# One more wait on the queue of input transfers of an eight-core graph network kernel: SyncE issues graph Y's loads only after the third adjacency tile of graph X has landed

## The chip, the cores and the metric

The kernel runs on the 8 NeuronCores of one Trainium2 chip, one copy a core, with no traffic between the cores. There are 16 graphs, two for each core, called X and Y here; every core reads its own two graphs and its own copy of the weights from the chip's memory. The metric is the device time of one execution in microseconds (us), that of the slowest core. TensorE is called PE in the profile, VectorE DVE, ScalarE ACT, GpSimd POOL and SyncE SP.

## What is computed

Four graph layers follow one another, each with a residual and a layer norm over the 128 channels. A graph has 512 nodes; `adj` is 512x512 and `x` is 512x128, all in f32. Cut to what matters:

```
x = LN(x + relu( D A' D x K0 ))           # A' = adj with ones on its diagonal, D from its row sums
h = x
for i in range(4):                        # GRU layers
    m = adj^T (h W_i)
    h = GRU_i(m, h)
x = LN(x + h)
x = LN(x + softmax-attention(x, edges where adj > 0) (x W_pre))
x = LN(x + D3 adj D3 x W3 + bias)
```

The first layer needs the row sums of the adjacency (its degrees), the adjacency itself turned by 128x128 transposes, `x` and `K0`.

## The kernel before

Each engine has its own list of instructions, written out by hand, and waits on semaphores. The adjacency of a graph lies in four row tiles of 128x512 (`a_raw_x` and `a_raw_y`, 256 KB each, tiles 0 to 3). X runs ahead of Y: X's first layer is worked off while Y's data arrives, and the eight GRU steps then alternate, X0 Y0 X1 Y1 and so on.

**SyncE** issues all transfers, in one queue (lines 213 to 231): the four adjacency tiles of X, X's node features (`x0`, which the profile calls `x_x`), `k0`; then the four adjacency tiles of Y, Y's features (`x_y`), `w1t`, the first layer's `wiht` and `whht`, the biases `bih` and `bhh`, the other layers' `wiht` and `whht`, and six small weights. No instruction among these waits for anything. Each transfer has its own semaphore; that of X's tile t is `a_in[X][t]`, raised by 16 when the tile has landed. HT is 2 and X is 0, so `a_in[X][HT]` is the semaphore of X's third tile, tile 2.

**PE** runs, in this order: a few dummy matmuls (`keep_awake`, line 447), the transposes of X's tiles 0 and 1 (`turn_adj`, line 255, with `keep_awake` between), those of tiles 2 and 3, the first layer's aggregation of X (lines 341 and 348), its linear part (line 323), the transposes of Y's four tiles (line 255 again, into `b_r`, `b_z`, `b_xn`, `b_hn`), the first half of Y's aggregation (line 341), the transposes of X's result (`b_t`, line 369), and then the first GRU aggregation of X (line 385), from which on the cores run alike.

**ACT** forms the degrees of X and of Y (`a_hi`, line 569), one tile after another, and copies turned pieces out of PSUM (`at_copy`, line 575). Its order is: X's degrees and copies, `x0_rooted(X)`, `degree(Y, 0)` to `degree(Y, 3)`, the four `at_copy(Y, k)`, `split_wh(0)` (line 586, needs `whht`), `first_hT(X)` (line 600).

**DVE** picks the diagonal of a tile (`loop_sum`, line 785). Y's tiles 0 and 1 are picked after X's scaling and ahead of the copy of X's aggregation (`l0_agg_copy(X, 0)`, line 828); tiles 2 and 3 are picked between X's two layer-norm halves (line 774). The biases are summed at line 868.

**POOL** scales Y's features with `scaled(Y, 0)` (`xs_y`, line 1218, needs `x_y`) and only after that runs `inverse_std("l0", X, 0)` (`rstd_x`, line 1190), which X's layer norm waits for.

Of the kernel before, what the change touches and what calls it, by code (L numbers as in the profile page):

```python
# [31 lines left out]
X, Y = 0, 1  # L32
# [4 lines left out]
def gnn_kernel(nc, x_in, adj_in, mask_in, k0_in, w1t_in, wiht_in, whht_in, bih_in, bhh_in,  # L37
               wpre_in, wpret_in, avec_in, w3_in, bias3_in, out):
    _, _, NT, C = x_in.shape
    N = NT * P  # L40
    L = w1t_in.shape[1]
    G = 3 * C
    STEPS = 2 * L
    HT = NT // 2
    HN = N // 2

    with ExitStack() as ctx:
# [9 lines left out]
        def sem(name):  # L57
            return ctx.enter_context(nc.semaphore(name))
# [77 lines left out]
        a_in = [[sem(f"a_in_{s}{t}") for t in range(NT)] for s in "xy"]  # L136
# [74 lines left out]
        @block.sync  # L211
        def _(sp):
            for s in GRAPHS:
                for t in range(NT):
                    sp.dma_start(a_raw[s][:, t, :], adj_in[s, :, t, :]).then_inc(a_in[s][t], 16)
                sp.dma_start(x0[s][:], x_in[s]).then_inc(x_in_sem[s], 16)
                if s == X:
                    sp.dma_start(k0[:], k0_in).then_inc(k0_loaded, 16)
            sp.dma_start(w1t[:], w1t_in).then_inc(w1_loaded, 16)
            for ls in (slice(0, 1), slice(1, L)):  # L220
                rest = min(ls.start, 1)
                sp.dma_start(wiht[:, ls, :], wiht_in[:, ls, :]).then_inc(wi_loaded[rest], 16)
                sp.dma_start(whht[:, ls, :], whht_in[:, ls, :]).then_inc(wh_loaded[rest], 16)
                if rest == 0:
                    for dst, src in ((bih[:], bih_in), (bhh[:], bhh_in)):
                        sp.dma_start(dst, src).then_inc(b_loaded, 16)
            for dst, src in ((wpret[:], wpret_in), (avec[:], avec_in), (wpre[:], wpre_in), (w3[:], w3_in),
                             (nmask[:], mask_in), (bias3[:], bias3_in.to_broadcast([P, C]))):
                sp.dma_start(dst, src).then_inc(post_loaded, 16)
            for s in GRAPHS:  # L230
                for h in HALVES:

                    if s == Y and h == 1:
                        sp.wait_ge(last_out_ready, 1)
                    else:
                        sp.wait_ge(out_ready[s], h + 1)
                    ts = slice(h * HT, (h + 1) * HT)
                    sp.dma_start(out[s, :, ts, :], xo[s][:, ts, :]).then_inc(out_stored, 16)
            sp.wait_ge(out_stored, 16 * len(GRAPHS) * len(HALVES))
# [1100 lines left out]
```

## Time and profile before

| what | us |
|---|---|
| time, median of 3 runs (lowest, highest) | 126.75 (126.37, 126.87) |
| the profiled execution: span of its slowest core, core 2 | 124.8 |
| the profiled execution: spans of the eight cores | 122.4 to 124.8 |
| core 2: PE busy, share of the span | 113.6 (91%) |
| core 2: DVE busy | 90.3 (72%) |
| core 2: ACT busy | 69.4 (56%) |
| core 2: POOL busy | 55.0 (44%) |
| core 2: HBM read | 4.80 MB |

A span runs from a core's first to its last instruction; the device time holds some start and end beside it. The profile gives no device time of its own for the profiled execution, so that execution's own time is known only as its span: the median of the runs lies 126.75 - 124.8 = 1.95 us above it. The input transfers fill the first 20 us of the span and leave the DMA engines idle after that until the output at its end; this case is about those 20 us.

### The profile page before, as it was taken

What the parts mean: (1) busy time and instruction counts of PE and PEld (TensorE: products, weight loads), DVE (VectorE), ACT (ScalarE), POOL (GpSimd) and SP (SyncE); (2) the same over time, 40 slices, a digit from 0 to 9 for tenths busy, and PEclk for the clock granted to TensorE, in tenths of its full rate; (3) what the DMA queues carried; (4) which work ended last, traced back from release to release, by engine and by line L of the source; (5) the groups of instructions that cost most, each with busy time, mean ns of one, the idle gap of its engine ahead of it and who ended that gap; (6) DMA issues with size and microseconds to landing.
All of it is one profiled execution on the core that took longest, in us unless ns stands there. A gap on an engine that the chain in (4) does not pass through costs nothing.

```text
span 124.8 us, 1812 instructions; the slowest of 8 cores (122.4 to 124.8 us)
## 1 busy us (share of the span) xinstructions
PE 113.6 (91%) x556; PEld 91.6 (73%) x556; DVE 90.3 (72%) x276; ACT 69.4 (56%) x141; POOL 55.0 (44%) x76
## 2 busy tenths in 40 slices
PE   5699989999999999999999999999999689999920
PEld 4488978488857878788788888888866478798810
DVE  0145598636993697999968748487999869698881
ACT  4272956652586557567475545654429979412261
POOL 3032286996246457065938120400592622612251
PEclk9999999999999999999999999999999999999997
DMA  3899982000000000000000000000000000000013
GB/s 87 219 278 288 332 290 53 0 0 3 0 0 0 5 0 0 0 0 0 0 3 5 0 0 0 0 0 0 0 3 5 0 0 0 0 0 0 0 45 126
DMA packets 4041, 5.43 MB, mean 44 GB/s; under 512 B 960, under 2 KB 2368, under 8 KB 4032
## 3 DMA queue, kind: packets, MB, share of 16 engines
q1 hardware_dynamic: 4032, 5.33, 14.3%
q8 instruction: 4, 0.07, 0.2%
q14 instruction: 5, 0.04, 0.1%
HBM read 4.80 MB, written 0.52 MB: 43 GB/s over the span
## 4 chain that ended last, share of the span: by engine, by line
PE 72%; DVE 14%; issue 5%; DMA 4%; POOL 3%; POOLq 1%; ACT 0%; DVEq 0%
PE b_u L385 6%; PE b_u L377 4%; PE b_u L376 4%; PE b_u L375 4%; DMA a_raw_x<-in_adj 4%; PE b_t L369 3%; PE b_lin L447 3%; PE b_r L376 3%; PE b_r L375 3%; PE b_r L377 3%; PE b_z L375 3%; PE b_z L377 3%; PE b_z L376 3%; DVE att_x L966 2%; PE b_agg L271 2%
## 5 line engine op out<-in xcount | busy, mean ns | idle before, releaser
L1190 POOL TENSOR_TENSOR rstd_x<-ve_x,exps 128x2 f32<-128x2 f32 x8 | 6.0, 745 | 14.6 <-DVE ve_x L761 8.7
L638 ACT ACTIVATE uT_hi<-b_u 128x512 fp32r<-128x512 f32 x8 | 4.8, 598 | 10.5 <-PE b_u L377 7.8
L1236 POOL TENSOR_TENSOR hT_lo_y<-hT_y,hT_hi_y 128x512 fp32r<-128x512 f32 x4 | 5.2, 1309 | 12.2 <-ACT hT_hi_y L606 8.8
L653 ACT ACTIVATE rg<-b_r,half_b 128x512 f32<-128x512 f32 x8 | 5.5, 690 | 7.7 <-PE b_r L377 7.7
L1190 POOL TENSOR_TENSOR rstd_y<-ve_y,exps 128x2 f32<-128x2 f32 x8 | 5.6, 704 | 9.2 <-DVE ve_y L761 3.2
L658 ACT ACTIVATE zg<-b_z,half_b 128x512 f32<-128x512 f32 x8 | 5.5, 689 | 5.8 <-PE b_z L377 5.8
L447 PE MATMUL b_lin<-ones,ident 128*128 128x256 f32 x16 | 7.0, 588 | 1.4 <-POOL exps L1147 1.4
L894 DVE SCALAR_TENSOR_TENSOR rg<-rg,hb 128x512 f32<-128x512 f32 x8 | 5.5, 693 | 3.0 <-ACT rg L653 3.0
L1228 POOL TENSOR_TENSOR wh_lo<-whht,wh_hi 128x384 fp32r<-128x384 f32 x4 | 4.2, 1055 | 7.1 <-ACT wh_hi L586 7.1
L1236 POOL TENSOR_TENSOR hT_lo_x<-hT_x,hT_hi_x 128x512 fp32r<-128x512 f32 x4 | 5.1, 1286 | 4.5 <-ACT hT_hi_x L606 4.5
L910 DVE SCALAR_TENSOR_TENSOR ng<-zg,ng 128x512 f32<-128x512 f32 x8 | 6.1, 761 | 1.0 <-ACT ng L663 0.6
L663 ACT ACTIVATE ng<-rg,bih 128x512 f32<-128x512 f32 x8 | 5.8, 725 | 1.7 <-DVE rg L899 1.4
L447 PEld LDWEIGHTS b_lin<-ones,ident 128*128 128x128 f32 x16 | 4.6, 313 | 2.1 <-POOL exps L1147 1.4
L647 ACT ACTIVATE hb<-b_hn,bhh 128x512 f32<-128x512 f32 x8 | 5.5, 683 | 0.5 <-PE b_hn L377 0.4
L899 DVE TENSOR_TENSOR rg<-b_xn,rg 128x512 f32<-128x512 f32 x8 | 5.5, 690 | 0.2
L883 DVE TENSOR_TENSOR uT_lo<-b_u,uT_hi 128x512 fp32r<-128x512 f32 x6 | 4.1, 686 | 2.1 <-ACT uT_hi L638 2.1
L1223 POOL TENSOR_TENSOR a_lo_y<-a_raw_y,a_hi_y 128x512 fp32r<-128x512 f32 x4 | 5.6, 1404 | 0.0
L785 DVE CUSTOM_DVE_ANT_0 picked<-a_raw_x,ident 128x128 f32<-128x128 f32 x4 | 1.3, 338 | 5.8 <-DMA a_raw_x<-in_adj 5.8
L375 PE MATMUL b_u<-a_hi_y,hn_hi_y 128*128 128x512 f32 x12 | 5.0, 414 | 0.0
L375 PE MATMUL b_u<-a_hi_x,hn_hi_x 128*128 128x512 f32 x12 | 5.0, 414 | 0.0
L377 PE MATMUL b_u<-a_hi_x,hn_lo_x 128*128 128x512 f32 x12 | 4.8, 396 | 0.0
L377 PE MATMUL b_u<-a_hi_y,hn_lo_y 128*128 128x512 f32 x12 | 4.7, 395 | 0.0
(341 smaller groups left out, 380.0 us busy)
## 6 DMA issues: line engine op xcount, KB each, us to landing
a_raw_x<-in_adj SPq DMA_DIRECT2D x4, 256.0 KB, 4.9
a_raw_y<-in_adj SPq DMA_DIRECT2D x4, 256.0 KB, 8.1
wiht<-in_wiht SPq DMA_DIRECT2D x1, 576.0 KB, 9.0
whht<-in_whht SPq DMA_DIRECT2D x1, 576.0 KB, 9.9
x_x<-in_x SPq DMA_DIRECT2D x1, 256.0 KB, 5.4
x_y<-in_x SPq DMA_DIRECT2D x1, 256.0 KB, 8.4
w1t<-in_w1t SPq DMA_DIRECT2D x1, 256.0 KB, 8.5
out<-xo_x SPq DMA_DIRECT2D x2, 128.0 KB, 1.9
```

The source lines that it names most:

```text
L375: nc.tensor.matmul(bank[:], w_hi, m_hi, start=start, stop=False)
L376: nc.tensor.matmul(bank[:], w_hi, m_lo, start=False, stop=False)
L377: return nc.tensor.matmul(bank[:], w_lo, m_hi, start=False, stop=stop)
L385: end = nc.tensor.matmul(b_u[:], x1[s][:, t, :], a_raw[s][:, t, :], start=(t == 0), stop=(t == NT - 1))
L447: nc.tensor.matmul(b_lin[:, 0:HN], ident[:], ones[:, 0:1].to_broadcast([P, HN]), start=True, stop=True)
L647: nc.scalar.activation(hb[:], b_hn[:], ACT.Identity, bias=bhh[:, layer, 2:3], scale=0.5)
L653: nc.scalar.activation(rg[:], b_r[:], ACT.Tanh, bias=half_b[:, layer, 0:1], scale=0.25)\
L663: nc.scalar.activation(ng[:], rg[:], ACT.Tanh, bias=bih[:, layer, 2:3], scale=0.5)\
L910: w = tick(nc.vector.scalar_tensor_tensor(ng[:], zg[:], 1.0, ng[:], ALU.subtract, ALU.mult))
L1190: nc.gpsimd.tensor_tensor(rstd[s][:, ts], ve[s][:, ts], exps[:, NT:NT + HT], ALU.pow)\
L1223: nc.gpsimd.tensor_tensor(a_lo[s][:, t, :], a_raw[s][:, t, :], a_hi[s][:, t, :].bitcast(F32), ALU.subtract).then_inc(a_lo_ready[s], 1)
L1236: nc.gpsimd.tensor_tensor(hT_lo[s][:], hT[s][:], hT_hi[s][:].bitcast(F32), ALU.subtract)\
```

## The change

SyncE's loop over the two graphs gets one wait ahead of Y's first transfer. Nothing else changes: the same transfers in the same order, and the other engines' lists are the same.

```diff
         @block.sync
         def _(sp):
             for s in GRAPHS:
+                if s == Y:
+
+                    sp.wait_ge(a_in[X][HT], 16)
                 for t in range(NT):
                     sp.dma_start(a_raw[s][:, t, :], adj_in[s, :, t, :]).then_inc(a_in[s][t], 16)
                 sp.dma_start(x0[s][:], x_in[s]).then_inc(x_in_sem[s], 16)
```

Behind this wait stand, on SyncE, the four adjacency tiles of Y, `x_y` and every weight but `k0`. Ahead of it stand X's four tiles, `x_x` and `k0`.

## Rows read from the trace of the kernel before

**Rows 1.** Span and mean granted PE clock of the cores
```profile
core: us from the first to the last instruction, mean granted TensorE clock
core 0: 123.0 us, clock 0.989
core 1: 122.5 us, clock 0.988
core 2: 124.8 us, clock 0.995
...
core 6: 122.9 us, clock 0.988
core 7: 123.6 us, clock 0.995
```

**Rows 2.** Core 2, chain that ended last: start us, us, what
```profile
0.79 4.56 DMA a_raw_x<-in_adj
...
7.37 1.71 PE b_lin L447 x4
...
21.44 3.44 PE b_u L385 x8
```

**Rows 3.** Core 2, SyncE in time: start us, us, issue
```profile
0.79 1.81 SPq L215 DMA_DIRECT2D a_raw_x<-in_adj  x4
...
3.59 2.17 SPq L215 DMA_DIRECT2D a_raw_y<-in_adj  x4
5.80 0.57 SPq L216 DMA_DIRECT2D x_y<-in_x  x1
...
7.59 0.60 SPq L223 DMA_DIRECT2D whht<-in_whht  x1
```

**Rows 4.** Core 2, landing times of a_raw_x, then of a_raw_y
```profile
DMA to landing us min/median/max: 4.6/4.9/5.2
...
DMA to landing us min/median/max: 6.0/8.1/8.3
```

**Rows 5.** Core 2, DMA issues: KB, us to landing
```profile
x_y<-in_x SPq DMA_DIRECT2D x1, 256.0 KB, 8.4
...
whht<-in_whht SPq DMA_DIRECT2D x1, 192.0 KB, 8.5
```

**Rows 6.** Core 2, users of the delayed data in time; brackets: idle before, releaser
```profile
15.54 0.61 ACT L569 ACTIVATE a_hi_y<-a_raw_y 128x512 fp32r<-128x512 f32 x1
...
17.37 0.76 POOL L1218 TENSOR_TENSOR xs_y<-x_y,d_y 128x128 f32<-128x128 f32 x2
...
17.46 0.60 ACT L575 ACTIVATE at_y<-b_r 128x512 f32<-128x512 f32 x1 [1.21 <-PE b_z L255]
...
19.78 0.54 ACT L586 ACTIVATE wh_hi<-whht 128x384 fp32r<-128x384 f32 x1
```

**Rows 7.** Core 7, chain that ended last, X's third tile
```profile
1.69 6.80 DMA a_raw_x<-in_adj
```

**Rows 8.** Core 7, the same instructions and issues in time
```profile
3.57 2.61 SPq L215 DMA_DIRECT2D a_raw_y<-in_adj  x4
...
6.23 0.69 SPq L216 DMA_DIRECT2D x_y<-in_x  x1
...
8.54 0.44 PE L255 MATMUL b_xn<-ident,a_raw_x 128*128 128x128 f32 x2 [1.32 <-DMA a_raw_x<-in_adj]
...
16.17 0.76 POOL L1218 TENSOR_TENSOR xs_y<-x_y,d_y 128x128 f32<-128x128 f32 x2
16.25 0.60 ACT L575 ACTIVATE at_y<-b_r 128x512 f32<-128x512 f32 x1 [1.22 <-PE b_z L255]
...
18.66 0.60 DVE L774 TENSOR_SCALAR x_x<-y_x,moments_x,rstd_x 128x128 f32<-128x128 f32 x2 [0.16 <-POOL rstd_x L1190]
...
19.52 0.47 PEld L369 LDWEIGHTS b_t<-ident,x_x 128*128 128x128 f32 x4
```

**Rows 9.** Core 7, DMA issues: KB, us to landing
```profile
x_x<-in_x SPq DMA_DIRECT2D x1, 256.0 KB, 7.3
...
x_y<-in_x SPq DMA_DIRECT2D x1, 256.0 KB, 9.8
```

**Rows 10.** Core 7, busy by stretches; the last three columns: granted clock, DMA share, GB/s
```profile
1.60:1.80 0.20, 0.20 (x1) 0.20 (x2) 0.00 (x0) 0.20 (x1) 0.20 (x1) 1.00 0.03 10
...
0.00:8.70 8.70, 5.96 (x19) 4.34 (x20) 1.55 (x7) 3.51 (x7) 2.20 (x12) 1.00 0.73 160
...
5.00:6.00 1.00, 1.00 (x6) 0.86 (x5) 0.30 (x2) 0.72 (x2) 0.00 (x0) 1.00 0.55 57
```

**Rows 11.** Core 6, the same columns
```profile
5.00:6.00 1.00, 0.74 (x4) 0.34 (x3) 0.27 (x2) 0.35 (x2) 0.00 (x0) 1.00 0.83 221
```

**Rows 12.** Core 2, PE transposes of X's tiles 0 and 1, then of tile 3: ns min/median/max
```profile
L255 PE MATMUL b_z<-ident,a_raw_x x4: 421/421/421, 5.9 to 6.9; 128*128 128x128 f32 x4
...
L255 PE MATMUL b_hn<-ident,a_raw_x x2: 272/272/272, 11.3 to 11.4; 128*128 128x128 f32 x2
```

## The prediction

> **What bounds the kernel now.** I read the list of cores first, since the time is that of the slowest. The spans differ by up to 2.3 us, and core 2 stands alone at 124.8 us; the next is core 7 at 123.6 [rows 1]. Then I read the chain of waits of core 2 in its first 25 us. It starts with the wait for X's first adjacency tile, which lands 4.56 us after its issue at 0.79 us, so at 5.35 us, and from there on the chain is PE without a gap until the GRU steps: X's transposes, dummy matmuls, the first layer. PE reaches the first GRU aggregation (line 385) at 21.44 us [rows 2], and from there to the end core 2 takes 124.8 - 21.44 = 103.4 us. So what this change can touch is the moment at which a core reaches line 385. Core 2 is late for two reasons, both ahead of Y: its first tile is late, and PE then runs at half pace. Its transposes of tiles 0 and 1 take 421 ns each, those of tile 3, from 11.3 us on, 272 ns [rows 12]; two dummy calls between them take 1.71 us [rows 2]. PE had sat idle just ahead of the first tile. The granted clock reads 1.00 throughout, so the durations, not that column, show the two levels (1.2 and 2.4 GHz).
>
> Core 7 is bound otherwise. There X's third tile is the late one: issued at 1.69, landed at 8.49 us [rows 7], and PE sits idle for 1.32 us until it comes [rows 8]. This is a wait that the change might be thought to shorten.
>
> **What the change adds.** One wait on SyncE costs nothing on that engine itself; what counts is when the transfers behind it are issued. Before, Y's first issue stands at 3.59 us on core 2 [rows 3] and at 3.57 us on core 7 [rows 8]. After, it stands where X's third tile has landed.
>
> Core 2: the third tile is issued about 2/4 of 1.81 us behind 0.79, at 1.7 us [rows 3], and lands some 5.0 us later (between the median 4.9 and the longest 5.2) [rows 4], at 6.7 us. Y's issues and all behind them move by 6.7 - 3.6 = 3.1 us.
>
> Core 7: the third tile lands at 8.5 us [rows 7], so they move by 8.5 - 3.6 = 4.9 us.
>
> **How much later does Y land?** No trace shows it, so I bound it from both sides. Lower end: the transfers of one queue are worked off in order, so an early issue buys nothing while X's bytes are still moving. X's six transfers are 5 x 262 + 66 = 1376 thousand bytes. On core 7, 8.7 us at a mean of 160 GB/s are 1392 thousand bytes [rows 10]: before, Y's bytes start to move at about 8.6 us whatever the issue time. After, they can start about 1.0 us behind the issue (first issue at 0.79 us, first packets just before 1.80 us [rows 3, 10]), at 9.5 us. This bubble costs 9.5 - 8.6 = 0.9 us on core 7; that is the lower end for core 7, since the wait moves no packet of Y forward. Upper end: every landing moves with its issue, 4.9 us on core 7 and 3.1 us on core 2. A middle value: Y's tiles behave after an empty queue as X's did after theirs. I take the lower end as the likeliest, because the queue ahead of Y is almost never empty and the bytes are what takes the time.
>
> One rule bears on the bubble. A transfer's semaphore is full only when its slowest DMA engine is done; on core 7, X's third tile took 6.80 us although the queue ahead of it held only two tiles [rows 7]. The Trainium skill says so in "DMA: Bandwidth & Descriptors", section "Why a DMA increments its semaphore by 16 and not by 1": the engines of one DMA finish independently and the semaphore counts them. 
>
> **Who waits for it, core 2.** Y's last adjacency tile is issued at about 3.59 + 3/4 x 2.17 = 5.3 us and lands 8.3 us later, at 13.6 us [rows 3, 4]. ACT takes it at 15.54 us and then sits idle for 1.21 us until its copy at 17.46 us [rows 6], so it may land 1.9 + 1.2 = 3.1 us later for nothing. `x_y` lands at 5.80 + 8.4 = 14.2 us [rows 3, 5]; POOL takes it at 17.37 us [rows 6]: 3.2 us of cover. The first layer's `whht` lands at 7.59 + 8.5 = 16.1 us [rows 3, 5] and is used at 19.78 us [rows 6]: 3.7 us. Even the upper end, 3.1 us, fits under all three. So the change costs core 2 nothing. It gives it nothing either: PE on core 2 never waits for X's tiles 1 to 3, and the first tile has its delay before Y's first issue could matter (Y is issued at 3.59 us, and its first packet could move 1.0 us later). **Core 2: 124.8 us, plus 0.**
>
> **Who waits for it, core 7.** Here the cover is thin. Y's last tile: issued at 3.57 + 3/4 x 2.61 = 5.5 us [rows 8]; ACT has 1.22 us of idle time behind the degrees [rows 8]. `x_y` is the tight one: it lands at 6.23 + 9.8 = 16.03 us, and POOL takes it at 16.17 us [rows 8, 9], 0.14 us later. Behind it on POOL stands `rstd_x`, then X's layer norm on DVE, which ends at 18.66 + 0.60 = 19.26 us; PE starts to use it at 19.52 us [rows 8], 0.26 us later. So a delay D of `x_y` costs core 7 D - 0.4 us. Lower end: 0.9 - 0.4 = 0.5 us, 123.6 + 0.5 = 124.1 us. Middle value: `x_y` is issued five issues of 0.45 us behind 8.5, so its own issue starts at about 10.3 us, and it takes what X's features took, 7.3 us [rows 9]: 17.6 us, D = 1.6, 1.2 us, 124.8 us, level with core 2. Upper end: D = 4.9, cost 4.5, 128.1 us. Core 7 becomes the slowest core from D = 1.6 us on. If X's tile came earlier for the change, up to the 1.32 us of PE's idle time would be given back; I count 0 of it.
>
> **The sum** goes by the profiled execution: the slowest core stays core 2 with 124.8 + 0 us, and with the 1.95 us that the median of the runs lies above that span, 126.8 us. Its own range is 126.2 to 127.4, the spread of the runs and 0.5%.
>
> **Rivals.**
>
> *Y becomes the bound on the cores whose third tile is late (slower).* Mechanism: SyncE's wait delays `x_y` and Y's tiles on a core like core 7; POOL stands at `xs_y`, and `rstd_x`, X's layer norm and PE behind it wait. It decides from D = 1.6 us. For it speaks the 0.14 us of cover and the rule above; against it, that bytes and not issues limit the stream, and that core 7 has 1.2 us to spare against core 2. With half of the upper end, D = 2.5, core 7 ends at 123.6 + 2.1 = 125.7, the time is 127.7 us; at the upper end 128.1 + 1.95 = 130.0 us. PE's new idle time may cost more than itself: core 2 shows a PE that ran at half pace after idle time [rows 12]. I put this rival at 127.9 us.
>
> *X's data comes sooner (faster).* Mechanism: without Y in the queues, X's tiles meet less traffic. For it: on core 7 the stream falls to 57 GB/s between 5 and 6 us [rows 10], just as Y's issues run. Against it: Y's bytes do not move then (1376 thousand come first), and core 6 has 221 GB/s in the same microsecond [rows 11]. To pay, it must also speed up core 2's first tile. If core 2's delay vanished and core 7 lost its 1.32 us, core 6's 122.9 us would be the slowest: 124.9 us. A smaller gain gives 125.5 to 126.1.
> The Trainium skill, "HBM Reference", section "Specifications (TRN2)", says that two cores share a domain of 716 GB/s. By that rule less traffic would help only near that limit; if 6 and 7 are such a pair, their 57 + 221 = 278 GB/s are far below it, so the trace gives this rival no support there.
>
> *The change does nothing*, because the third tile has landed when SyncE gets there, is excluded: SyncE gets there at 3.6 us and the tile lands at 6.7 us or later.
>
> **Chances and range.** Core 2 stays the bound: 0.53, 126.8 us. Y becomes the bound: 0.32, 127.9 us, from 127.4 to 130.0. X sooner: 0.15, 124.9 to 126.1. About 0.5% (0.63 us) is what a measurement of this kernel can tell from no change. Faster by more than that 0.15, within it 0.53, slower 0.32. The range runs from 125.7 to 128.7 us: it leaves out some 0.08 below and 0.1 above.
>
> **What would show each step.** (1) SyncE's issues of Y start at 6.5 to 8.5 us, and their landing times are shorter than the 8.1 us median of before. (2) The stream shows a dip of about 1 us behind X's bytes, and Y's landings move by about 1 us, not by 3 to 5. (3) The slowest core still has a late first tile and slow transposes, and reaches line 385 at about 21.4 us. (4) On late cores POOL's `xs_y` has new idle time that ends with `x_y`; more than 1.6 us there, or idle time of PE ahead of Y's transposes, would make the forecast wrong on the slow side. (5) PE's wait for X's third tile of 1.3 us on core 7 is unchanged; if it is gone, or if the first tile lands earlier on every core, it is wrong on the fast side.

## The result, and the profile after

The changed kernel takes 128.58 us (127.40 to 128.67, 4 runs) against 126.81 us (126.37 to 127.11, 4 runs) of the kernel before on the same chip: the ratio is 1.0192, with an interval of 1.0142 to 1.0241. The forecast of 126.8 us was wrong; the rival "Y becomes the bound" has the right side and the right size. Some executions of these kernels are slower at a lower clock, and every ratio and table here leaves them out. The profiled execution took 128.55 us, 1.75 us more than its longest span. All line numbers behind the wait are 3 higher than before.

Spans and clocks of the profiled execution, which answer to [rows 1]:

```profile
core: us from the first to the last instruction, mean granted TensorE clock
core 0: 122.7 us, clock 0.987
core 1: 125.5 us, clock 0.992
core 2: 126.8 us, clock 0.982
core 3: 122.5 us, clock 0.992
core 4: 123.1 us, clock 0.986
core 5: 125.9 us, clock 0.996
core 6: 124.9 us, clock 0.995
core 7: 122.2 us, clock 0.985
```

Two groups stand apart: cores 1, 2, 5 and 6 take 124.9 to 126.8 us, cores 0, 3, 4 and 7 122.2 to 123.1. Each of the pairs 0/1, 2/3, 4/5, 6/7 has one of either kind. The first thing to ask is what the four have in common, and it is the third tile of X. The chain of waits of core 2, to set beside [rows 2] and [rows 7] (start us, us, what):

```profile
1.70 6.22 DMA a_raw_x<-in_adj
8.31 6.84 DMA a_raw_y<-in_adj
...
23.63 3.44 PE b_u L388 x8
```

Before, the chain held one transfer and then PE all the way. Now the third tile lands at 1.70 + 6.22 = 7.92 us, SyncE is released, and the chain goes on through Y's second tile, issued at 8.31 and landed at 15.15 us. The same on core 2 in time (start us, us, engine, line; brackets: idle before, and what ended it):

```profile
7.94 1.75 SPq L218 DMA_DIRECT2D a_raw_y<-in_adj  x4
...
14.14 0.29 DVE L788 CUSTOM_DVE_ANT_0 picked<-a_raw_y,ident 128x128 f32<-128x128 f32 x1 [2.50 <-DMA a_raw_y<-in_adj]
...
15.17 0.29 DVE L788 CUSTOM_DVE_ANT_0 picked<-a_raw_y,ident 128x128 f32<-128x128 f32 x1 [0.73 <-DMA a_raw_y<-in_adj]
...
15.39 0.42 DVE L831 COPY agg_x<-b_u 128x256 f32<-128x256 f32 x1
...
15.96 0.78 PE L326 MATMUL b_agg<-k,agg_x 128*128 128x128 f32 x4 [2.07 <-DVE agg_x L831]
...
16.24 0.71 POOL L1177 TENSOR_TENSOR deg_y<-deg_y,exps 128x2 f32<-128x2 f32 x1 [5.00 <-DVE deg_y L797]
...
18.24 0.76 POOL L1221 TENSOR_TENSOR xs_y<-x_y,d_y 128x128 f32<-128x128 f32 x2
```

DVE stands for 2.50 + 0.73 us at the picks of Y's tiles 0 and 1. Behind them in its list is the copy of X's own aggregation, `agg_x`, and PE stands idle for 2.07 us until that copy is made. So X's first layer waits for Y's data. POOL takes `xs_y` at 18.24 us, behind Y's degrees; it does not wait for `x_y`, which landed at 9.74 + 7.4 = 17.1 us:

```profile
9.74 0.94 SPq L219 DMA_DIRECT2D x_y<-in_x  x1
```

```profile
x_y<-in_x SPq DMA_DIRECT2D x1, 256.0 KB, 7.4
```

Core 1 shows the same row with 2.23 us, here with the start of its first GRU aggregation from its chain of waits:

```profile
15.76 0.68 PE L326 MATMUL b_agg<-k,agg_x 128*128 128x128 f32 x4 [2.23 <-DVE agg_x L831]
```

```profile
21.84 3.43 PE b_u L388 x8
```

In the kernel before, core 7, a core with a late third tile as well, the same three steps (second pick, copy, first matmul) follow one another without any wait for Y:

```profile
12.33 0.28 DVE L785 CUSTOM_DVE_ANT_0 picked<-a_raw_y,ident 128x128 f32<-128x128 f32 x1
...
13.60 0.42 DVE L828 COPY agg_x<-b_u 128x256 f32<-128x256 f32 x1 [0.98 <-PE b_u L341]
...
14.29 0.61 PE L323 MATMUL b_agg<-k,agg_x 128*128 128x128 f32 x4
```

Why the tiles come so late is in the stream. Core 2 and its neighbour core 3, microsecond by microsecond (busy time and instructions of PE, PEld, DVE, ACT, POOL; the last three columns are the granted clock, the busy share of the DMA engines and GB/s):

```profile
8.00:9.00 1.00, 1.00 (x7) 0.95 (x8) 0.58 (x5) 1.00 (x3) 0.21 (x1) 1.00 0.76 271
9.00:10.00 1.00, 1.00 (x9) 0.86 (x8) 0.78 (x7) 0.41 (x3) 0.27 (x1) 1.00 0.02 6
10.00:11.00 1.00, 1.00 (x10) 0.97 (x9) 0.96 (x5) 1.00 (x3) 0.61 (x2) 1.00 0.60 57
11.00:12.00 1.00, 1.00 (x8) 0.90 (x7) 0.65 (x3) 0.80 (x3) 0.24 (x1) 1.00 0.74 76
12.00:13.00 1.00, 1.00 (x7) 0.90 (x6) 0.00 (x0) 0.04 (x1) 0.00 (x0) 1.00 0.73 115
...
17.00:18.00 1.00, 1.00 (x6) 1.00 (x5) 0.97 (x7) 0.17 (x2) 0.88 (x2) 0.50 0.96 317
```

```profile
10.00:11.00 1.00, 1.00 (x6) 0.90 (x5) 0.64 (x5) 0.87 (x3) 0.02 (x1) 1.00 1.03 348
11.00:12.00 1.00, 1.00 (x9) 0.92 (x8) 0.59 (x3) 1.00 (x5) 0.00 (x0) 1.00 0.98 332
12.00:13.00 1.00, 1.00 (x12) 1.00 (x11) 0.69 (x3) 0.70 (x3) 0.61 (x1) 1.00 1.03 371
```

Core 2's stream is empty from 9 to 10 us (6 GB/s), about the bubble that the prediction drew. What it did not draw is the three microseconds behind it, at 57, 76 and 115 GB/s, while core 3, whose third tile had come early and whose Y had been issued at 6.00 us, moves 348, 332 and 371 GB/s. The busy share tells that this is not only a lack of work: core 2's DMA engines are busy for 0.60 of the microsecond and move 57 GB/s, core 3's for 1.03 and move 348, so a busy engine on core 2 moves 95 against 338, three and a half times less.

So slow a stretch does not need an empty queue: core 7 before moves 57 GB/s at a busy share of 0.55 from 5 to 6 us [rows 10], with all of X and the first tiles of Y already issued. What the change takes from a late core is the fast stretch between two slow ones. In the kernel before the late cores move 318 to 403 GB/s in each microsecond from 8 to 11 us, and with these bytes come X's last and Y's first tiles; after the change the late cores move 45 to 284 GB/s from 8 to 9 us and 6 to 100 from 9 to 11. On core 2 all of Y then lands behind the slow stretch.

The second loss is the clock. Behind its idle time, PE on core 2 has a granted clock of 0.50, 1.2 GHz, from about 16.4 to about 19.8 us, and from its first matmul of `b_agg` to the first GRU aggregation it takes 23.63 - 15.96 = 7.67 us. Core 1, whose clock stays at 1.00, takes 21.84 - 15.76 = 6.08 us for the same stretch. So the low clock costs about 1.6 us on the cores on which it happens, and that is the step from spans of 125.5 to 126 us to spans of 126.8. It does not happen in every execution.

### The profile page after: what moved, and what is told of

The parts are those of the page before. It is cut to its first block, busy times and chain, and to the rows that moved or that the text cites. A ratio compares the mean times of both kernels' runs of the same rounds, so it can differ in the third digit from the quotient of the medians.

```text
span 126.8 us, 1812 instructions; the slowest of 8 cores (122.2 to 126.8 us)
## 1 busy us (share of the span) xinstructions
PE 113.8 (90%) x556; PEld 91.8 (72%) x556; DVE 90.5 (71%) x276; ACT 69.9 (55%) x141; POOL 55.0 (43%) x76
## 4 chain that ended last, share of the span: by engine, by line
PE 64%; DVE 14%; DMA 10%; issue 5%; POOL 3%; SPq 1%; POOLq 1%; ACT 0%; DVEq 0%
PE b_u L388 5%; DMA a_raw_y<-in_adj 5%; DMA a_raw_x<-in_adj 5%; PE b_u L380 4%; PE b_u L379 4%; PE b_u L378 4%; PE b_r L379 3%; PE b_r L380 3%; PE b_t L372 3%; PE b_r L378 3%; PE b_z L378 3%; PE b_z L379 3%; PE b_z L380 3%; DVE att_x L969 2%; PE b_agg L274 2%
## 5 line engine op out<-in xcount | busy, mean ns | idle before, releaser
L450 PE MATMUL b_lin<-ones,ident 128*128 128x256 f32 x16 | 5.6, 486 | 1.4 <-POOL exps L1150 1.4
L450 PEld LDWEIGHTS b_lin<-ones,ident 128*128 128x128 f32 x16 | 3.6, 250 | 1.9 <-POOL exps L1150 1.4
```

The costliest lines, as they stand in the source:

```text
L450: nc.tensor.matmul(b_lin[:, 0:HN], ident[:], ones[:, 0:1].to_broadcast([P, HN]), start=True, stop=True)
```

## The experiments

Two theories were held against each other. **Empty queue:** the loss is there where Y is issued only after X's bytes have stopped moving, and what it costs is the slow restart. **Held back:** the loss grows with the time by which Y is held back. Beside them stood the question of what turns late data into lost time: DVE's list, the clock, or POOL. Chips and hours shift the kernel before by a few tenths of a us, so each ratio is to the kernel before on the same chip, and kernels that ran on different chips are compared only through it.

This table is worked out from the spans of all runs that were compared. Of each pair of cores the later and the earlier one are averaged over the four pairs; the slowest core is a median. The 21 runs of the kernel before are those of one chip; on the two others it has 123.6 and 123.4, 122.5 and 122.4, 124.0 and 123.9 in these columns.

| kernel | ratio (interval) | later core of a pair | earlier core | slowest core |
|---|---|---|---|---|
| before (21 runs) | 1 | 123.5 | 122.6 | 123.9 |
| wait on X's first tile | 0.999 (0.9954, 1.0027) | 123.4 | 122.3 | 123.8 |
| wait on X's second tile | 1.002 (0.9981, 1.0058) | 123.6 | 122.6 | 124.3 |
| the change, again | 1.0228 (1.0165, 1.029) | 126.2 | 122.6 | 127.0 |
| wait for all of X and `k0` | 1.0382 (1.0334, 1.043) | 127.7 | 124.5 | 128.8 |
| the change, weights held back | 1.0104 (1.0064, 1.0144) | 124.8 | 122.3 | 125.0 |
| the change, dummy matmuls | 1.0188 (1.0141, 1.0235) | 125.8 | 124.6 | 126.5 |
| the change, copies first | 1.0164 (1.0122, 1.0207) | 125.7 | 123.7 | 126.2 |

The time lies 1.7 to 1.8 us above the slowest core's span in every kernel, so all of the difference is in the spans. On the same chip the change adds 2.7 us to the later core of a pair and nothing to the earlier one.

### Where the wait stands

The changed kernel itself, on the chip of the 21 runs of the kernel before.

> The changed kernel as it is, once more, beside the next three on one chip. Expected: 1.6 to 2.2% above the kernel before; the cores whose third tile is late issue Y at 7.3 to 8.0 us and reach the first GRU step at 21.4 to 22.5 us (23.6 where the granted clock falls), the others at 18.7 to 19.6 us; exactly one late core in each of the pairs 0/1, 2/3, 4/5, 6/7.

Measured: 128.81 us (127.61 to 129.54), ratio 1.0228 [1.0165, 1.029], a little over the expected range. The late cores were 1, 2, 5 and 6, one in each pair, issuing Y at 7.8 to 8.1 us and reaching the GRU steps at 21.9 to 22.1; the early ones issued it at 6.1 to 6.4 and got there at 18.5 to 18.9. From 9 to 10 us the late four moved 9, 20, 1 and 2 GB/s. No core of this profiled execution fell to the low clock at the wait for `agg_x`, and its slowest span is 125.9 us; its time, 127.61 us, is the lowest of the six.

Wait for X's first tile:

```diff
-                    sp.wait_ge(a_in[X][HT], 16)
+                    sp.wait_ge(a_in[X][0], 16)
```

> The wait asks for X's first tile instead of its third; Y's issues then start at about 4.1 to 5.4 us (the first tile's landing before), while X's bytes are still moving. Theory (the queue runs empty on cores whose X data is late and Y's restart there is slow): the queue never runs empty, so Y lands as before and the time is that of before, 126.4 to 127.1 us. Rival (every landing moves with its issue, here 1 to 2 us): between the kernels before and after, about 127.3 to 127.8 us.

Measured: ratio 0.999. Y is issued at 4.2 to 4.5 us, 0.6 to 0.9 us later than before, and nothing comes of it. No core has a microsecond under 120 GB/s between 8 and 13 us.

Wait for X's second tile, `a_in[X][1]`:

> The wait of the change, but for X's second tile instead of its third. Theory (the loss is the queue that has run dry when Y is issued): Y is issued about 0.5 to 1 us earlier than in the changed kernel, near 5.5 us on early and 6.5 us on late cores, with two tiles and the features still on their way; loss between that of the wait on the first tile (ratio 0.999) and that of the change (1.019): 1.003 to 1.012. Rival (the loss comes from holding Y back as such, by the time it is held): it should be about three quarters of the change's, 1.012 to 1.016.

Measured: ratio 1.002 [0.9981, 1.0058], below what "held back" asks for (1.012 to 1.016), and its middle below what "empty queue" asks for too (1.003 to 1.012), whose range the interval reaches. The expected issue times missed: Y is issued at 4.6 to 5.4 us on the late cores too, since X's second tile is not late on any core of this execution, only the third. Core 4, late here (its third tile lands at 8.86 us), issues Y at 5.28 us and has no hole; its lowest microsecond from 8 to 13 us is this:

```profile
11.00:12.00 1.00, 1.00 (x10) 0.97 (x9) 0.97 (x4) 1.00 (x3) 0.58 (x2) 1.00 1.02 127
```

The late cores 1 and 2 go lower, to 88 and 68 GB/s, but only from 11 us on, behind a fast stretch of 234 to 395 GB/s from 8 to 11 us. By these traces it is where the slow stretch stands, before or behind Y's first tiles, that counts. Y's second tile shows it: on the late cores it lands at 10.8 to 11.4 us in the kernel before, at 10.7 to 12.1 here and at 14.5 to 15.4 in the changed kernel. From here to the changed kernel Y's issue moves by 2.1 to 2.8 us and the landing by more than 3.

So up to 1.8 us of holding Y back cost nothing that can be measured, and the next 2.1 to 2.8 us on a late core cost 2.6 us (126.2 - 123.6 for the later core of a pair). The loss is not in proportion to the delay; it begins somewhere between an issue at 5.4 us and one behind the landing of the late third tile.

Wait until all of X and `k0` have landed:

```diff
-                    sp.wait_ge(a_in[X][HT], 16)
+                    sp.wait_ge(k0_loaded, 16)
```

> The wait asks for k0, the last transfer ahead of Y, so that the queue runs empty on every core before Y is issued. Theory: issues start at about 8 us on early cores and 9.5 us on late ones, 1.5 us later than after the change, with about 1 us of dead queue on all; the time is 129.5 to 131 us, and early cores lose their lead too. Rival (only the wait for one late tile matters, as it is the same tile that PE waits for): about the time after the change, 128.6 us.

Measured: 130.46 us, ratio 1.0382. Now even the early cores issue Y only at 8.0 to 8.4 us, and all cores lose. Core 2, a late one, in time and by microseconds:

```profile
9.28 1.75 SPq L218 DMA_DIRECT2D a_raw_y<-in_adj  x4
...
17.64 0.99 PE L326 MATMUL b_agg<-k,agg_x 128*128 128x128 f32 x4 [3.93 <-DVE agg_x L831]
```

```profile
9.00:10.00 1.00, 1.00 (x8) 0.90 (x7) 0.82 (x6) 0.39 (x3) 0.47 (x1) 1.00 0.00 0
10.00:11.00 1.00, 1.00 (x10) 0.97 (x10) 0.96 (x5) 0.97 (x3) 0.60 (x2) 1.00 0.00 0
11.00:12.00 1.00, 1.00 (x6) 0.88 (x6) 0.46 (x3) 0.69 (x2) 0.05 (x1) 1.00 1.00 84
```

The hole is two microseconds of nothing, and behind it the DMA engines are busy all the time at 84 GB/s, while core 3 moves 371. PE waits 3.93 us for the same copy as in the changed kernel.

The early cores of this execution answer a question that the others leave open: whether a stopped stream always comes back slowly. Core 5 moves nothing from 8 to 9 us, and then:

```profile
9.00:10.00 1.00, 1.00 (x10) 0.95 (x9) 0.97 (x4) 0.80 (x3) 0.63 (x1) 1.00 0.71 158
10.00:11.00 1.00, 1.00 (x9) 0.92 (x8) 0.85 (x4) 0.82 (x4) 0.41 (x1) 1.00 0.84 268
```

Its partner, core 4, moves 7 and 0 GB/s in these two microseconds. All four early cores come back like this, at 102 to 182 and then 186 to 289 GB/s, while their partners move 0 to 7 and then 0 to 94. The four late cores, which start while a partner streams, are at 57 to 139 GB/s from 11 to 13 us (core 4, starting last, at 37 and 86). So the slow restart is not what an empty queue does by itself; it comes with a partner that streams.

The same wait as in the change, but only ahead of `x_y`, with Y's tiles issued as before:

```diff
+                if s == Y:
+                    sp.wait_ge(a_in[X][HT], 16)
                 sp.dma_start(x0[s][:], x_in[s]).then_inc(x_in_sem[s], 16)
```

> The kernel before with the same wait on X's third tile placed behind Y's four adjacency tiles, ahead of x_y and the weights. Theory: Y's 1.05 million bytes keep the queue filled until long after the wait is over, so nothing lands later by more than a few tenths: within 0.5% of before. Rival (x_y with its 0.14 us of cover on POOL is the path by which the change costs, and it lands later with its issue): 1 to 2% slower.

Measured: 126.29 us, ratio 1.0023 [0.998, 1.0066]. The wait itself, and holding back `x_y` and all the weights, cost nothing: Y's four tiles are in the queue meanwhile. `x_y` does not even land later for it: at 15.0 to 15.9 us on the late cores, at 15.2 to 16.0 before. What the change loses, it loses through the tiles of Y.

### A queue that is kept filled

`w1t` and the first layer's `wiht` and `whht` (655 thousand bytes) moved ahead of Y's tiles, once with the wait behind them and once without it, that is without the last line here; the lines that issued them further back are taken out:

```diff
             for s in GRAPHS:
+                if s == Y:
+                    sp.dma_start(w1t[:], w1t_in).then_inc(w1_loaded, 16)
+                    sp.dma_start(wiht[:, 0:1, :], wiht_in[:, 0:1, :]).then_inc(wi_loaded[0], 16)
+                    sp.dma_start(whht[:, 0:1, :], whht_in[:, 0:1, :]).then_inc(wh_loaded[0], 16)
+                    sp.wait_ge(a_in[X][HT], 16)
```

> The changed kernel, its wait left in place, with three transfers (w1t, the first layer's wiht and whht, 655 thousand bytes) issued ahead of the wait instead of behind Y, so that the queue is never empty while SyncE waits. Y's issues stand at the same 6 to 8.5 us as after the change. Theory (the empty queue and the slow restart are the loss): the late cores' Y stream has no hole, Y lands only by the 655 thousand bytes later (2.2 us at 290 GB/s) than before the change, and the time equals that of the same order without the wait (run e6), 0 to 1.5% above before. Rival (the late issue itself is the loss): this run is 2% or more slower than e6 and at or above the 1.9% of the change.

> The kernel before with the same three transfers moved ahead of Y's, and no wait. Both theories: Y lands 2.2 us later than before for the bytes alone, which the cover of some cores does not hold (x_y has 0.14 us on core 7 of the profile before), so 0 to 1.5% slower than before. It is the base of the comparison with e5.

Measured: 128.01 us, 1.0206 [1.0154, 1.0258], with the wait, and 127.98 us, 1.0184 [1.0131, 1.0236], without. The totals agree, as "empty queue" asks and against the rival, which wanted 2% more with the wait. The two are not clean to compare, though. The bytes put ahead of Y cost more than expected, and on all cores: without the wait the earlier cores of the pairs are at 124.5 us on average, with it at 123.3. The later ones are at 125.5 and 125.7. In the profile without the wait, cores 1 and 5 also run for over 3 us at a granted clock of 0.50, core 1 from about 7.8 us and core 5 from about 9.8 us. Both kernels have a thin microsecond, here core 3 with the wait and core 1 without it:

```profile
11.00:12.00 1.00, 1.00 (x10) 0.98 (x9) 0.96 (x5) 0.84 (x3) 0.52 (x2) 1.00 0.38 54
```

```profile
11.00:12.00 1.00, 1.00 (x7) 0.83 (x7) 0.00 (x0) 0.00 (x0) 0.03 (x1) 0.87 0.92 88
```

The fill outlasted the release: on core 3 with the wait Y is issued at 8.63 us, and the last transfer of the fill lands at 11.97 us. So this pair speaks for "empty queue", weakly; the kernels with the wait on other tiles carry it.

### The partner

The change, and in addition the weights are issued only when Y's second tile has landed:

```diff
+            sp.wait_ge(a_in[Y][1], 16)
             sp.dma_start(w1t[:], w1t_in).then_inc(w1_loaded, 16)
```

> The changed kernel with a second wait: the weights behind Y are issued only when Y's second tile has landed. In every trace so far one core of each pair (0 and 1, 2 and 3, 4 and 5, 6 and 7) has X's third tile late, and its partner streams on at 200 to 370 GB/s while the late core's Y restarts at under 100. If the partner's traffic is what starves the restart: the early core has only Y's 1.3 million bytes queued and falls silent at about 11 us, so the late core's stream picks up a little sooner, Y's second tile lands in under 6.5 us from its issue instead of 7.0, and the time is 0 to 1% below that of the change. Rival (a restart is slow whatever the partner does): the same 7.0 us to landing, and the time at or above the 1.9% of the change, since the weights come later still.

Measured: 126.71 us, ratio 1.0104 to the kernel before, against 1.0192 and 1.0228 for the change alone, each on another chip; its interval, 1.0064 to 1.0144, lies below that of the second and just touches that of the first. A late core's own weights stand behind Y in the same queue in either kernel, and land behind it in both; so what changes for its Y should be what the partner sends, but no run holds back the weights of one core alone. The hole is the same, and what comes behind it is better: core 2 issues Y at 7.98 us, as in the changed kernel, and the median landing of Y's tiles is 6.0 us after the issue instead of 6.9.

```profile
10.00:11.00 1.00, 1.00 (x9) 0.95 (x9) 0.96 (x5) 0.99 (x3) 0.59 (x2) 1.00 0.84 84
...
12.00:13.00 1.00, 1.00 (x7) 0.89 (x6) 0.00 (x0) 0.07 (x1) 0.00 (x0) 1.00 0.85 240
```

The row to look at is the last: 240 GB/s where the changed kernel has 115. In that microsecond the last tile of the partner's Y lands (12.43 us), and its weights have been issued only from 11.12 us on; it moves 84 GB/s, where it moved 371. Moving the weights back in time gives back about half of the loss, which supports that the slow restart and the partner's traffic belong together. It doesn't tell how much of the first two microseconds behind the hole is the partner's doing, since there the partner still moves its own Y (350 and 301 GB/s).

Is the same quiet a gain for the kernel before?

```diff
+            sp.wait_ge(a_in[Y][0], 16)
             sp.dma_start(w1t[:], w1t_in).then_inc(w1_loaded, 16)
```

> The kernel before with one wait on SyncE further back: w1t and all weights behind it are issued only when Y's first adjacency tile has landed. Theory (the partner core's traffic is what makes one core of each pair late, and the weights are part of it): w1t is issued at 10 to 12 us, Y's last tile and x_y of the late cores land 0.5 to 1.5 us earlier, since the partner's weights stay out of their way, and nothing waits for the weights (whht0 lands by 17 us, used at 19.8): ratio 0.993 to 1.000. Rival (the traffic of the partner does not matter, the gain of the same wait on the changed kernel was only a change in which core was late): ratio 1.000 to 1.006, landings of Y unchanged.

Measured: 126.3 us, ratio 1.0029 [0.9991, 1.0066], in the range of the rival. No gain. With both queues filled the weights of the partner are not what the slowest core waits for.

### What turns late data into lost time

DVE picks the diagonals of Y's tiles 0 and 1 behind both copies of X's aggregation instead of ahead of them, on the changed kernel:

```diff
-            loop_sum(Y, 0)
-            loop_sum(Y, 1)
             l0_agg_copy(X, 0)
-            degrees(Y, 0)
             l0_agg_copy(X, 1)
+            loop_sum(Y, 0)
+            loop_sum(Y, 1)
+            degrees(Y, 0)
```

> The changed kernel with DVE's two picks of Y's tiles 0 and 1 moved behind the two copies of X's aggregation. Theory (DVE, standing at the pick of Y's second tile, holds back the copy that PE waits for): PE does X's linear part at about 14 us and waits for Y's tiles only at its transposes; the time falls by 1 to 2 us, to 126.8 to 127.6 us. Rival (PE needs Y's tiles next anyway, the order on DVE is a bystander): 128.2 to 128.7 us, the idle time moved to the transposes.

Measured: 127.89 us, ratio 1.0164 [1.0122, 1.0207], against 1.0192 for the change; the intervals overlap, and the time lies between the two expectations. PE's wait for `agg_x` is gone, and little is won: the later cores of the pairs gain 0.5 us (125.7), and the earlier ones lose 1.1 (123.7). The chain of core 4, the slowest:

```profile
8.76 6.91 DMA a_raw_y<-in_adj
15.69 0.73 ACT a_hi_y L572 x2
16.76 0.72 POOL deg_y L1177
17.89 0.72 POOL d_y L1216
19.51 0.65 POOL rstd_x L1193
...
22.55 3.44 PE b_u L388 x8
```

The same tile of Y, landed at 15.67 us, now reaches X's layer norm by way of ACT, `deg_y`, `d_y` and `rstd_x`, because POOL's list has Y's degrees ahead of `rstd_x`. The kernel's lists tie X to Y at three places (DVE's picks, ACT's degrees, POOL's `d_y` and `xs_y`), and to mend one moves the wait to the next.

Dummy matmuls for PE in the gap in front of `b_agg`, on the changed kernel:

```diff
             l0_agg(X, 1)
+            keep_awake(6)
             l0_lin(X, 0)
```

> The changed kernel with six more dummy calls of keep_awake (12 matmuls of 0.22 us, 2.6 us) between X's aggregation and its linear part, where PE sat idle for 2.07 us on the slowest core and then ran at a granted clock of 0.50 for some 3 us. If that clock is a part of the loss: the slowest cores no longer show 0.50 there, and the time falls from 128.6 by 0.8 to 1.5 us, to about 127.4. Rival (the clock is a bystander and DMA alone sets the time): no change, or slower by up to 0.6 us, since the dummy work outlasts the idle time of 2.07 us.

Measured: 128.15 us, ratio 1.0188 [1.0141, 1.0235]. Neither expectation is met (about 127.4 us, or no change to 0.6 us slower). The low clock is gone; core 0, a late one:

```profile
17.00:18.00 1.00, 1.00 (x11) 1.00 (x10) 0.87 (x5) 0.36 (x2) 0.82 (x3) 1.00 1.09 362
```

In its six runs no core has a mean clock under 0.984; in the nine of the changed kernel 12 of 72 have. The slowest core of the profiled execution took 125.8 us where the changed kernel's took 126.8. But the dummies stand in the list of every core, and those that had no gap pay for them: the earlier cores go from 122.6 to 124.6 us, and the slowest, by the median of the runs, only from 127.0 to 126.5. The clock's part of the loss is seen in core 1 beside core 2; what taking it away in this manner nets is 0.5 us, which the ratios, 1.0188 beside 1.0192 and 1.0228, do not tell from nothing.

The last one asks after a step of the prediction, that core 2 was the slowest before because PE idled ahead of its first tile. One more dummy call ahead of X's transposes, in the kernel before:

```diff
-            keep_awake(3)
+            keep_awake(4)
             turn_adj(X, 0)
```

> The kernel before with one more dummy call for PE ahead of X's first transposes (4 instead of 3), so that PE's idle time in front of a late first tile is shorter. If core 2's lateness in the profile of before came from PE's slow pace behind that idle time (transposes of 421 ns where later ones take 272), its transposes of tiles 0 and 1 run at about 272 ns, the slowest core reaches the GRU steps at 20.2 to 20.8 us instead of 21.4, and the ratio is 0.992 to 0.998. If the landing of Y's data and not PE's pace set the slowest core in most executions, the ratio is 0.998 to 1.005.

Measured: 125.52 us, ratio 0.9993 [0.9946, 1.0039]. There is no gain that can be measured. Core 2 has no idle time ahead of its first transposes and still does those of the first tiles at the slow pace:

```profile
L255 PE MATMUL b_r<-ident,a_raw_x 128*128 128x128 f32 x4 | 1.3, 421 | 0.0
...
L255 PE MATMUL b_hn<-ident,a_raw_x 128*128 128x128 f32 x4 | 0.8, 272 | 0.0
```

The case itself did not come up in this trace, though: its first tiles landed at 4.1 to 4.6 us on all cores, against 5.35 us on core 2 before. And the slow pace ended here at about 6.5 us, where on core 2 before, with 1.05 us of idle time of PE ahead of the first tile, it went on to about 10 us. So this run shows that a late first tile is not what sets the time of most executions. It leaves the prediction's reason for core 2's lateness open.

## Why the prediction was wrong, step by step

**Core 2 is the bound, and its lateness is fixed: wrong.** That was one execution. In the 21 runs of the kernel before, each of the eight cores was the slowest at least once, core 2 twice. What is stable is that one core of each pair is late, and which one changes: by X's third tile 0, 3, 4 and 7 in the profile of before, 1, 2, 5 and 6 in that of after. The rows for this were there, in the streams of cores 6 and 7 [rows 10, 11]; the step took the two cores for two different cases, where they are two ends of one. The 1.95 us between span and time was also a little high: it is 1.7 to 1.8 us in every run.

**Y's issue on a late core: right in kind, 0.5 to 1.2 us too late.** Forecast 8.5 us, found 7.35 to 7.98. The landing times of Y's tiles were to be shorter than the 8.1 us median [rows 4], and they are (core 2 after):

```profile
DMA to landing us min/median/max: 6.2/6.9/7.2
```

X's third tile comes at 7.92 us on core 2 against 8.49 on core 7 before, and PE's wait for it is 0.77 us instead of 1.32. This does not speak for the rival "X sooner": core 7 was the latest of its execution, where cores 0 and 3 had the tile at 7.99 us.

**How much later does Y land: the first of the two steps that failed.** The lower end, 0.9 us, was taken as the likeliest, because the queue "is almost never empty and the bytes are what takes the time". The queue was not empty before; the change empties it, and that is the whole change. By the trace the empty microsecond is there as worked out, and then comes a restart at 57 to 115 GB/s. And D is not one number. Y's second tile landed at 11.4 us on core 7 before and at 15.15 us on core 2 after, 3.7 us later; Y's last tile at 14.0 and 16.4 us, 2.4 us later; `x_y` at 16.0 and 17.1 us, only 1.1 us later. The lower end of 0.9 us, at which the prediction priced `x_y`, was nearly right for `x_y`, and four times too small for the tile that mattered.

The prediction's other source on the bubble was that the engines of one DMA finish independently and its semaphore counts them (the Trainium skill, "DMA: Bandwidth & Descriptors", section "Why a DMA increments its semaphore by 16 and not by 1"). From this it drew that engines run dry while SyncE waits. The trace does not show it for the stream as a whole: core 2 still moved 287 and 271 GB/s from 7 to 9 us, around the landing of the third tile at 7.92 us, with `x_x` and `k0` behind it. How far the 16 engines lay apart was not measured.

**Who waits: the second step that failed, as the wrong user was priced.** The step took ACT's copy and POOL's `xs_y` as the first to feel a late Y. The first is DVE's pick of Y's tile 1, which stands in its list ahead of X's `agg_x`. Its cover on core 7 was 13.60 - 11.4 - 0.28 = 1.9 us. With that tile's D of 3.7 us this gives 1.8 us, and the copy is indeed 15.39 - 13.60 = 1.79 us later on core 2 after than on core 7 before (the same rows added up, and no test of its own). POOL's place with its own D gives 1.1 - 0.4 = 0.7 us, 124.3 us on core 7, and core 2 stays the bound at 124.8: with the landing of `x_y` exactly right, the prediction's sum would still have said "no change". And with DVE's pick in view but D = 0.9 us, the cover would have held. So both steps had to be right: 3.7 us instead of 0.9 for Y's second tile, and DVE's pick of it instead of POOL's `xs_y`. That DVE's place is only the first of several is shown by the kernel with the copies first, at 1.0164 where the change has 1.0192.

**Core 2 costs nothing even at the upper end: true of an early core only.** It was worked out with a third tile landing at 6.7 us, an early core's. Cores like that did lose nothing (the earlier ones of the pairs are at 122.6 us before and after). In the profile after, core 2 is a late one.

**"Y becomes the bound": right in side and size, not in mechanism.** Its price was 127.9 us (127.4 to 130.0), found 128.58. But it had POOL wait for `x_y` with D = 2.5 us; the delay of `x_y` was 1.1 us, under the 1.6 us that it asked for, and POOL took `xs_y` 1.1 us after `x_y` had landed. That its price came near is in part luck. Its remark that PE's new idle time may cost more than itself is confirmed by core 1 beside core 2: 1.6 us where the granted clock falls to 0.50. The rows it leaned on [rows 12] show this less well, as the first transposes can run at half pace without idle time ahead of them too.

**The partner was dismissed too soon.** The prediction held that 57 + 221 = 278 GB/s were far below the 716 GB/s of a shared domain, and so gave no weight to it. The runs support that two cores of a pair disturb each other far below that. In the kernel before, from 9 to 10 us, core 0 and core 1:

```profile
9.00:10.00 1.00, 1.00 (x8) 0.89 (x7) 0.78 (x6) 0.41 (x2) 0.24 (x1) 1.00 1.08 403
```

```profile
9.00:10.00 1.00, 1.00 (x10) 0.95 (x9) 1.00 (x5) 0.61 (x2) 0.70 (x1) 1.00 0.90 164
```

The Trainium skill, "HBM Reference", section "Specifications (TRN2)", puts the share of each core at about 358 GB/s with both streaming. The trace does not agree at this scale: 403 and 164 here, 57 and 348 behind the hole. Over a few microseconds one core of a pair gets most, and it can be the other one shortly after.

## What to carry to other kernels

A wait in front of a transfer is priced by how much is left in the queue when it is released. As long as enough bytes are still to come it costs nothing (up to 1.8 us of it here, ratio 1.002). On core 2 of the changed kernel the rest, part of X's last tile, `x_x` and `k0`, was used up about 1.1 us after the release, and Y's bytes were not there yet. Where the stream runs out like that, it costs the hole and, beside a partner that streams, a restart that was several times slower than the stream. Before a core is called the slow one, compare several runs or look at its partner; the cost of an edit is the cost on the core that happens to be late. And of data that comes later, the user to price is the first one in any engine's list, even where it stands there for the other graph's sake, and with the delay of its own transfer: behind one late issue the tiles came 3.7 us later and `x_y` 1.1 us.

## What was not expected of the hardware

In both traces of the changed kernel one core of each pair 0/1, 2/3, 4/5, 6/7 has X's third 256 KB tile at 6.0 to 6.4 us and the other at 7.3 to 8.1, and which one it is changes from run to run. A stream that had stopped came back at 57 to 115 GB/s for three microseconds while the partner moved 332 to 371, with its DMA engines busy for 0.60 to 0.74 of the time. That the partner's traffic takes part in this is supported by the kernel that holds the weights back (240 GB/s instead of 115 from 12 to 13 us, and half of the loss). Beside partners that moved next to nothing, streams that had stopped came back at 102 to 182 GB/s in their first microsecond and 186 to 289 in the second (the wait for all of X). What two cores share when their sum is only 405 GB/s (10 to 11 us, cores 2 and 3) stays open. PE's first transposes took 421 ns each on one core that had idled ahead of them and on another that had not.

None of these kernels beats the kernel before: the best, with the wait on X's first tile and with one more dummy call, are at 0.999, which is no difference.
